# Graph layer with experts on one core: edge groups in reverse order, and expert tiles run between them

### Which function is being tuned?

```python
xn = layernorm(x)
# messages: block-diagonal weight per relation, scaled by the edge's weight, summed at the destination
gnn[dst] += edge_weight * (xn[src] @ blockdiag(W[edge_type]))
# mix: linear attention over all nodes, 8 heads of 32, elu + 1 features
q, k, v = split(xn @ Wqkv.T);  q, k = elu(q) + 1, elu(k) + 1
t  = q @ (k.T @ v) / (q @ sum(k) + eps)          # per head
x1 = layernorm(t + xn) * g1 + b1n
mix = layernorm(gelu(x1 @ W1.T + b1) @ W2.T + b2 + x1) * g2 + b2n
x = x + gnn + mix
# experts: the best 2 of 8 for each node, hidden width 1024
xf = layernorm(x);  top_w, top_i = top_k(xf @ Wg + bg, 2);  w = softmax(top_w)
out = x + sum_e w[e] * (gelu(xf @ EW1[e] + eb1[e]) @ EW2[e] + eb2[e])
```

### What does the change do?

The edge groups are taken from the last to the first, so the node tiles with high numbers are complete first. The ring has eight slots. The key part now goes with 13 groups and the mix with three groups a round, 13 rounds and two more to drain (58 groups up to there, `EARLY`). The value projection of the attention is applied once, after the sum over nodes, and not for each tile; the bias of the second mix product is folded in elsewhere. Four of the five node groups (tiles 20 to 24, 15 to 19, 10 to 14, 5 to 9) are dispatched while edges still run, the fourth of them during the steps; each has a check on the edge bounds, and goes the late way if they don't allow it. From the first three a plan of ten visits is drawn up, each of one expert and 256 rows that are all there. Then come 20 steps, each of one expert tile and two edge groups; padding rows are taken where no visit is left. After the last edge the remaining node group is dispatched, and the experts run over the rows that are left. The one-hots have a lag of one pair in place of two, the pair sums use two PSUM banks in place of four, and it is VectorE and not TensorE that waits for the gather.

```diff
...
-HALF = GT // 2
 NG = -(-E // (GT * P))
-SLOTS = 6
-ROUNDS = NG // SLOTS
...
+BLK = 2
+RB = 3
+VT = 2
+KG = -(-NT // 2)
+ROUNDS = -(-NT // 2)
+EARLY = KG + RB * (ROUNDS + 2)
+STEPS = (NG - EARLY) // BLK
+VISITS = STEPS // VT
+RK = 2
+DISPATCH = ((4, 5), (3, 8), (2, 10), (1, None))
+EARLY_D = len(DISPATCH)
+LAST_D = EARLY_D - 1
+LEAD = 6
+def window_group(d):
+    r = DISPATCH[d][1]
+    return EARLY if r is None else KG + RB * r
+def sent_group(d):
+    r = DISPATCH[d][1]
+    return EARLY + BLK * 5 + 1 + LEAD if r is None else KG + RB * (r + 3) + 1 + 4
+TOTAL = 2 * LG * X
+PAD_ROW = X * CAP
+JUNK = PAD_ROW + P
+SLOT_ROWS = JUNK + (EARLY_D + 1) * 2 * LG * P
 def build(nc, a, out):
     assert X_CUTS[-1] == NT and (NT - 1) * P + LAST_ROWS >= N
...
+            for n in range(STEPS):
+                load_tile(sp.value_load(steprow[0:1, n // VT, n % VT:n % VT + 1], min_val=0, max_val=PAD_ROW), n, 0)
+                if n == 1:
+                    store_group(LAST_D)
+            load_tile(PAD_ROW, STEPS, 0)
...
+            for q in range(NG):
+                if q >= SL:
+                    pool.wait_ge(groups_used, q - SL + 2)
+                for j in range(GT):
+                    c = column(q) + j
+                    pool.indirect_dma_start(
+                        out=ring[:, q % SL, j, :], out_offset=None, in_=y_dram[:, :],
+                        in_offset=bass.IndirectOffsetOnAxis(ap=idx[:, c:c + 1], axis=0))\
+                        .then_inc(gathered[q % SL], 16)
+                for d in range(EARLY_D):
+                    if q == sent_group(d):
+                        scatter(d)
+                if q == window_group(LAST_D) + 3:
+                    deviation(LAST_D)
+                if q == EARLY:
+                    pool.wait_ge(out_started, 32)
+                    pool.wait_ge(out_stored, 16 * LAST_D)
+                n, r = divmod(q - EARLY - LEAD, BLK)
+                if n >= 0 and r == BLK - 1:
+                    add(n)
+            for n in range((NG - EARLY - LEAD) // BLK, STEPS - 1):
+                add(n)
+            cnt = pool.alloc_register("pool_count")
+            pool.load(cnt, latei[0:1, 0:1])
...
+            def add(n):
+                pool.wait_ge(result_ready[0], n + 1 + ONE)
+                if n:
+                    pool.wait_ge(added[0], 16 * n)
+                pool.indirect_dma_start(
+                    out=out[:, :], out_offset=bass.IndirectOffsetOnAxis(ap=toki[:, n % 2:n % 2 + 1], axis=0),
+                    in_=yo[:, n % 2, :], in_offset=None, compute_op=ALU.add).then_inc(added[0], 16)
...
+            def edges(k, slot):
+                b = 2 * (BLK - 1 - k)
+                with pe.Fori(pe.snap(bounds[b], min_val=0, max_val=NT - 1),
+                             pe.snap(bounds[b + 1], min_val=1, max_val=NT)):
+                    p = pe.snap(pair, min_val=0, max_val=NG * NT)
+                    pe.wait_ge(pair_added, p + ONE)
+                    for j in range(GT):
+                        pe.wait_ge(onehot_ready, p * GT + (j + 1))
+                        mm = pe.matmul(banks[:, bass.ds(p % 2, 1), 0:C], oh[:, k % 2, j, :],
+                                       ring[:, slot, j, :] if isinstance(slot, int) else
+                                       ring[:, bass.ds(slot, 1), j, :].rearrange("p o c -> p (o c)"),
+                                       start=(j == 0), stop=(j == GT - 1))
+                        mm.then_inc(pair_done if j == GT - 1 else onehot_used[j], 1)
+                    pe.reg_add(pair, pair, 1)
+            def group(q):
...
+            def summed(t):
+                pe.wait_ge(k_ready, t + 1)
                 for c in range(CC):
-                    last = pe.matmul(p6[:, c * KW:c * KW + P + 1], ks[:, c * P:(c + 1) * P], vs[:, c, :],
-                                     start=False, stop=False, skip_group_check=True)
+                    last = pe.matmul(g_banks[c][:, 0:C + 1], ks[:, t % 2, c * P:(c + 1) * P], xn[:, t, :],
...
+            keys(0)
+            for t in range(NT):
+                if t + 1 < NT:
+                    keys(t + 1)
+                if t % 2 == 0:
+                    group(t // 2)
+                if t == 0:
+                    pe.wait_ge(mask_kept, 1)
+                summed(t)
...
+            for i in range(ROUNDS + 2):
+                stage = [i - r if r is not None else None for _, r in DISPATCH]
...
+                group(KG + RB * i + 1)
...
+            turn(0, 0)
+            for n in range(STEPS):
+                v = n // VT
+                w1, w2 = ew_sets[v % 2]
+                if n % VT == 0:
+                    pe.wait_ge(weights_loaded[v % 2], 32 * (v // 2 + 1))
+                q = EARLY + BLK * n
+                up(n, w1, 0)
+                group(q)
+                if n == 2:
+                    rows_turn(LAST_D, 0)
+                if n == 3:
+                    rows_turn(LAST_D, 2)
+                if n == 4:
+                    gate(LAST_D, xfT_after)
+                if n == 5:
+                    rank(LAST_D)
+                turn(n + 1, 0)
+                group(q + 1)
+                if n == 2:
+                    rows_turn(LAST_D, 1)
+                down(n, w2, 0)
+                if n % VT == VT - 1:
+                    weights_done(v % 2)
+            def late_dispatch(d, b):
+                for k in range(3):
+                    rows_turn(d, k, b)
+                gate(d, xfT_after)
...
+            def edges(q, stored=0):
+                if q % BLK == 0:
+                    dve.load(bounds, ranges[0:1, 2 * (NG - BLK - q):2 * (NG - q)])
+                dve.wait_ge(gathered[q % SL], 16 * GT * (q // SL + 1))
+                alone(dve)
+                b = 2 * (BLK - 1 - q % BLK)
                 dve.reg_mov(used, started)
                 dve.reg_mov(started, pair)
-                with dve.Fori(dve.snap(bounds[2 * s], min_val=0, max_val=NT - 1),
...
+                        dve.wait_ge(pair_done if j == GT - 1 else onehot_used[j], free + 1)
+                        c = column(q) + j
+                        dve.tensor_scalar(oh[:, q % 2, j, :], iota[:, bass.ds(d * P, P)], dstf[:, c:c + 1], ew[:, c:c + 1],
+                                          ALU.is_equal, ALU.mult).then_inc(onehot_ready, 1)
+                    if stored:
+                        dve.wait_ge(out_stored, 16 * stored)
+                        alone(dve)
                     add_pair(p)
...
+            def window(d, g):
+                b = d % 2
+                edges_settled()
+                dve.engine_nop().then_inc(settled, 1)
+                for j in range(LG):
+                    ch_w.step(dve.bn_stats(st3[:, j, :], acc[:, g * LG + j, :]))
+                ch_w.wait(apart=True)
+                for j in range(LG):
+                    ch_w.step(dve.bn_aggr(mv3[:, j, :], st3[:, j, :]))
+                ch_w.wait(apart=True)
+                dve.tensor_scalar(var3, mv3[:, :, 1], EPS_LN, None, ALU.add).then_inc(var_ready, 1)
+                if d >= 2:
...
+                ch.link(dve.tensor_copy(availi[:, :], y_bank[:, TOTAL:TOTAL + X]))
+                ch.link(dve.tensor_scalar(availi[:, :], availi[:, :], (VT * P).bit_length() - 1, None,
+                                          ALU.arith_shift_right))
...
+            for n in range(STEPS):
+                v = n // VT
+                if n % VT == 0:
+                    dve.load(e_regs[v % 2], visite[0:1, v:v + 1])
+                last_e, e = e, dve.snap(e_regs[v % 2], min_val=0, max_val=X - 1) if n % VT == 0 else e
+                q = EARLY + BLK * n
+                if n == 0:
+                    window(LAST_D, DISPATCH[LAST_D][0])
+                edges(q, EARLY_D if n == 0 else 0)
+                if n:
+                    early_result(n - 1, last_e)
+                dve.wait_ge(meta_ready[0], n + (1 + ONE))
+                weight_chosen(ch_m, e, n % 2)
+                edges(q + 1)
+                turned(n + 1, 0)
+                meta_kept(n + 1, (n + 1) % 2, 0)
+                if n == 4:
+                    chosen[LAST_D] = choose_early(LAST_D, DISPATCH[LAST_D][0])
+                if n == 5:
+                    place_early(chosen[LAST_D], LAST_D, DISPATCH[LAST_D][0], turn_bank)
...
+            dve.wait_ge(rows_sent, 16 * 2 * LG * (EARLY_D - 1))
+            base = EARLY_D * D_STEPS
+            cnt = dve.alloc_register("dve_count")
+            dve.load(cnt, latei[0:1, 0:1])
+            LW = 2 * LG + LG + 1
+            with dve.Fori(0, dve.snap(cnt, min_val=1, max_val=NT // LG)) as i:
...
+            ch_p.link(dve.scalar_tensor_tensor(countf, real, float(-P), countf, ALU.mult, ALU.add))
...
```

More of the change, by code:

```diff
@@ new lines, in build @@
+        rs1 = rest.take(2)
+        st2 = rest.take(12).rearrange("p (i s) -> p i s", i=2)
+        mv2 = rest.take(4).rearrange("p (i s) -> p i s", i=2)
+        rs2 = rest.take(2)
+        disp = Space(sb("dispatch", [P, DISP])[:, :], DISP)
```

(188 more changed lines are left out.)

1357 lines of the change are left out of this document (689 added, 668 removed).

### What did one profiled run look like?

One profiled execution on the slowest core, in us unless ns is written; L12 is line 12 of the kernel. 1 busy time (PEld: TensorE's weight loads), 2 busy tenths in 40 slices (PEclk: granted clock), 3 DMA queues, 4 the chain that ended last, 5 costly groups with the idle time before them and its releaser, 6 DMA issues.

```text
span 1107.7 us, 20864 instructions
## 1 busy us (share of the span) xinstructions
PE 921.8 (83%) x5084; PEld 752.9 (68%) x5085; DVE 510.6 (46%) x1797; ACT 350.9 (32%) x806; POOL 550.2 (50%) x582
## 2 busy tenths in 40 slices
PE   4883999877878677887887851999999999999995
PEld 2441655556656565665665751999999999999994
DVE  4751444446667666677777660222222222222221
ACT  2441222213212222222123630334334333443332
POOL 4453777777777777777772574122122212222121
PEclk9999999999899999999999555999999999999998
DMA  8889333333333333333331563232342432422221
GB/s 305 344 335 313 109 105 104 104 104 104 105 104 105 105 104 104 104 104 104 102 105 54 212 222 122 35 105 41 111 109 38 136 88 34 112 36 38 38 34 24
DMA packets 54490, 129.17 MB, mean 117 GB/s; under 512 B 11102, under 2 KB 34142, under 8 KB 49024
## 3 DMA queue, kind: packets, MB, share of 16 engines
q0 software_dynamic: 29200, 65.38, 23.3%
q1 hardware_dynamic: 22128, 44.63, 11.6%
q10 hardware_dynamic: 3136, 18.86, 4.5%
HBM read 84.69 MB, written 44.15 MB: 116 GB/s over the span
## 4 chain that ended last, share of the span: by engine, by line
PE 46%; POOL 28%; issue 14%; DVE 6%; DMA 2%; ACT 2%; DVEq 1%; ACTq 1%; SPq 0%; POOLq 0%
POOL arena L395 27%; PE banks L894 17%; PE banks L887 17%; PE banks L651 4%; PE banks L756 2%; PE banks L641 1%; PE banks L865 1%; DMA ln2b<-in_vecs 1%; DVE st L913 1%; DVE oh L1017 1%; PE banks L836 1%; ACT xnT L439 1%; PE banks L719 0%; DVE arena L1047 0%; SPq L298 0%
## 5 line engine op out<-in xcount | busy, mean ns | idle before, releaser
L395 POOL DMA_INDIRECT arena<-rel_messages,idx x392 | 374.4, 955 | 130.5 <-issue 130.5
L756 PE MATMUL banks<-arena,oh 128*128 128x256 f32 x976 | 248.9, 400 | 84.6 <-DVE oh L1017 39.2
L756 PEld LDWEIGHTS banks<-arena,oh 128*128 128x128 f32 x976 | 182.6, 195 | 150.8 <-issue 129.1
L422 POOL DMA_INDIRECT out<-arena,toki x55 | 85.5, 1554 | 330.5 <-DVEq L1304 324.1
L614 ACT ACTIVATE arena<-banks,eb1T 128x128 f32<-128x128 f32 x440 | 159.8, 368 | 270.3 <-PE banks L887 241.5
L1017 DVE TENSOR_SCALAR oh<-iota,dstf,ew 128x128 f32 x488 | 140.5, 361 | 111.2 <-PE banks L756 59.4
L887 PE MATMUL banks<-arena,xn 128*128 128x128 f32 x992 | 118.4, 277 | 2.4 <-ACT arena L614 1.7
L887 PEld LDWEIGHTS banks<-arena,xn 128*128 128x128 f32 x992 | 117.1, 194 | 4.8 <-ACT arena L614 2.3
L894 PE MATMUL banks<-xn,arena 128*128 128x256 f32 x496 | 112.2, 379 | 0.0
L894 PEld LDWEIGHTS banks<-xn,arena 128*128 128x128 f32 x496 | 91.8, 190 | 11.2
L887 PE MATMUL banks<-arena,xnT 128*128 128x128 f32 x768 | 90.7, 275 | 1.0 <-ACT arena L614 1.0
(11 more groups left out here) (138 smaller groups left out, 945.3 us busy)
## 6 DMA issues: line engine op xcount, KB each, us to landing
rel_messages<-arena SPq DMA_DIRECT2D x24, 1024.0 KB, 4.5
xn<-in_ew ACTq DMA_DIRECT2D x8, 1024.0 KB, 6.0
xnT<-in_ew ACTq DMA_DIRECT2D x8, 1024.0 KB, 7.0
arena<-expert_rows SPq DMA_DIRECT2D x56, 132.0 KB
arena<-rel_messages,idx POOLq DMA_INDIRECT x392, 2.8
out<-acc SPq DMA_DIRECT2D x1, 3200.0 KB, 14.3
acc<-in_x SPq DMA_DIRECT2D x1, 1280.0 KB, 14.6
acc<-in_x SPq DMA_DIRECT2D x1, 1152.0 KB, 8.6
```

Source lines behind the costliest of these rows:

```text
L395: pool.indirect_dma_start(out=ring[:, s, j, :], out_offset=None, in_=y_dram[:, :], in_offset=bass.IndirectOffsetOnAxis(ap=idx[:, c:c + 1], ...
L422: pool.indirect_dma_start(out=out[:, :], out_offset=bass.IndirectOffsetOnAxis(ap=toki[:, 0:1], axis=0), in_=yo, in_offset=None, compute_op ...
L756: mm = pe.matmul(pg[:, bass.ds(p % 4, 1), 0:C], oh[:, s % 2, j, :], ring[:, s, j, :], start=(j == 0), stop=(j == GT - 1))
```

### How long did it take before?

| what | value |
|---|---|
| time, median of 3 runs | 1112.68 us (1111.34 to 1112.86) |
| the profiled execution's own time | 1109.44 us |
| its span | 1107.7 us |
| TensorE (PE) busy | 921.8 us, 83% |
| GpSimd (POOL) busy | 550.2 us, 50% |
| VectorE (DVE) busy | 510.6 us, 46% |
| ScalarE (ACT) busy | 350.9 us, 32% |
| mean granted TensorE clock | 0.948 |
| chain that ended last, by engine | PE 46%, POOL 28%, issue 14%, DVE 6% |

### Faster or slower?

New time over old: 0.9834, so faster.

The kernel after takes 1094.17 us (median of 4 runs, 1093.37 to 1096.28) against 1112.77 us before: ratio 0.9834, 95% interval 0.9813 to 0.9855. It is faster by 18.6 us, where 83 us had been forecast, and lies above the range of 988 to 1072 us. The profiled execution took 1096.28 us, its span is 1094.5 us.

A forecast was written before the change was run, and what follows sets the result against it. GpSimd and TensorE were to limit the mixing in lock-step, TensorE the steps and last tiles. Start 110, keys 88, mixing 262, steps 266, last dispatch 40 and 35 tiles 266 gave 1032 us; predicted 1030 us, range 988 to 1072.

The forecast's parts named there:

- the mixing term: Mixing stretch, 45 edge groups: TensorE and GpSimd near their limit in lock-step, about 17.5 us a round, 262 us with three dispatches.
- The edge groups had been taken as all alike: Edge products on TensorE throughout: every edge group counted at the average 248.9/98, 2.54 us in the mixing sum.
- The start and the keys: Messages up to 110 us, then 25 key tiles over 13 edge groups, 50 + 33 us of TensorE, estimated 88 us.
- The steps: 20 expert tiles under the last 40 gathers: TensorE sets the pace, 13.3 us each with in-order waits, 266 us.
- The risk of padding: Steps: some spent on padding if three node groups don't fill ten visits of 256 rows, 15 us a visit.
- The last dispatch: After the last edge: one node group dispatched, scatter and counts in series, about 40 us.
- the remaining 34 tiles: Expert tiles at the end: forecast as 35 tiles at 7.6 us, 266 us.
- No tile goes away, so the gain is idle time that gets filled: Whole kernel: no tile and no gather goes away, so the gain is TensorE idle time that gets filled.
- The rival named in the forecast: Mix rounds and steps: engines wait in order, one group of lag, two PSUM banks; 20 and 16 us, about 1125 us.
- The clock: Start of the last expert tiles: smaller risk of a low granted clock, 0.50 around the dispatch before.

### Why was the prediction wrong in size, and right in direction?

**The main cause.** The change makes the kernel faster by 18.6 us and not by the 83 us forecast, because the three early dispatches are not free in the mixing rounds. With the dispatches taken out of those rounds, the 45 edge groups of the mixing took 265.0 us in place of 317.5 us: 52.5 us go to them. Of these, 33.9 us are idle time of TensorE, whose waits for one-hots are 86.5 us with the dispatches and 52.4 us without, and 18.6 us are its busy time. VectorE makes the statistics, centering, choice and slots in order with the one-hots that TensorE needs for every edge group, so TensorE stands for up to 10.9 us at a time, against 5.4 us without the dispatches. Two more runs tie it to VectorE's order: with the statistics and centering made three times, 19.9 us of added work, the kernel took 1113.9 us, 19.7 us more; with the same work moved behind one edge group it took 1087.3 us, 6.9 us less. The rival, GpSimd's waits and scatters, was tried by itself: with the scatters three groups later GpSimd waited 25 us less for the rows' slots from the dispatches and 25.5 us more for a free place in the ring of gathered groups, and the time stayed, 1095.2 us. How the 33.9 us divide among the parts of a dispatch is not shown: VectorE's busy time in the stretch is 30.9 us higher with the dispatches and its own idle time 21.6 us.

**The step that failed** is the mixing term: "about 17.5 us, 262 us with the dispatches of three node groups"; the stretch took 317.5 us. The 17.5 us a round fits rounds without dispatch (17.7 us measured with the dispatches taken out); 15 of them already make 262 us, so the dispatches had been put down at nothing. That came from a count of two engines, TensorE and GpSimd. VectorE, at 138.6 us of 200 before, was left out of the round's balance, though it had to do the same mix for three groups instead of six, plus the dispatches. In the kernel after it is busy 231.8 of 317.5 us there, the most of any engine. Its sum alone would not have shown the loss, as 231.8 us over 15 rounds are 15.5 us a round; its place ahead of the one-hots makes the difference.

That 17.5 us came so near for plain rounds is in part luck. The forecast had TensorE and GpSimd both near their limit, and it is TensorE and VectorE that keep each other waiting: with the dispatches taken out, 52.4 of TensorE's 55.0 us of idle time were waits for one-hots, while GpSimd stood for 44.6 us because its ring was full.

**The edge groups had been taken as all alike**, 2.54 us each (248.9 / 98). An edge group costs TensorE by the node tiles that it touches, 2.04 us for each pair of group and tile (248.9 / 122), and the reversed order puts the groups with two tiles first. By its rows (eight a pair) the trace has 19 pairs in the 13 groups of the keys, 59 in the 45 of the mixing, 44 in the 40 of the steps. Estimated from 2.04 us a pair, that is 6 us more than forecast in the keys, 6 us more in the mixing, and 12 us less in the steps.

**The start and the keys** were a little dearer: the first key product came at 114.5 us against 110 (113.8 us before, so this is no effect of the change), and the key stretch took 95.3 us against 88. Its edge products took 38.0 us, where 13 average groups had been put at 33 us, and its first edge group is late: VectorE makes the checks on the edge bounds ahead of the first one-hots, and the first attention sum comes at 126.3 us, 11.8 us after the first key product. The late group is the same mechanism as in the mixing, once and small.

**The steps had been forecast slightly too dear.** TensorE was to set the pace at 12.5 us of work and 13.3 us a step, with GpSimd at some 12 us. The down products of the first and the last step lie 230.1 us apart, 12.1 us a step, and the whole stretch of 20 steps took 255.7 us with a slow first step, against 266 us. The 12.5 us of work were too much, by the edge groups above, and so was the surcharge for waits: between those two down products TensorE is busy 221.5 us, 11.7 us a step. It sets the pace, but by little. GpSimd does not stop either: from 640 to 760 us its gathers and scattered adds (92.7 us) and the 0.3 us ahead of each of the 90 fill the whole 120 us, 12.0 us a step. So both engines are at their limit there, and by this count a faster TensorE alone would gain little; no run tries it. The risk of padding did not come about: 20 early and 34 late tiles make 54, the number that the reference's own choice of experts needs, so all 20 steps had real rows. Before there were 55 tiles; the kernel after also masks the 75 padding rows of the last node tile, and that this is the reason is likely and was not tried.

**The last dispatch** took 39.4 us against 40, and the remaining 34 tiles 272.1 us, 8.0 us each with the start of the first and the end of the last one, against 35 tiles at 7.6 us, 266 us. **Together**, 4.5 us at the start, 7.3 in the keys, 55.5 in the mixing and 6.1 in the last tiles came on top, and 10.3 in the steps and 0.6 in the last dispatch came off, so that 62.5 us of the sum were missed and 55.5 of them in the term that failed.

**"No tile goes away, so the gain is idle time that gets filled" was wrong.** TensorE's idle time rose, from 185.9 to 212.7 us, and its busy time fell by 40.0 us: the key and value projection went from 47.6 to 26.5 us, a bias product of 17.9 us is gone, and the gate products went from 22.1 to 13.6 us, since most of them now run at the full clock (60 of the 100 rows at a mean of 252 ns, against 361 ns before); the attention sum, now 257 columns wide, went the other way, from 16.9 to 26.0 us. One expert tile went away too. The idle time that the steps save is spent again in the mixing rounds, which have 45 edge groups where they had 74 before (98 less 24).

**The rival named in the forecast**, lock-step in order with rounds of 20 us and steps of 16 us and a time of 1125 us, had the right place in the rounds and the wrong reason for their length. The mean round was 21.2 us (317.5 / 15), but rounds without dispatch stay at 17.7 us, and the steps at 12.1 us, with the same lag of one pair and the same two banks.

**The clock** had been named as a small risk for the last tiles. There it came, at a granted clock of 0.51 ahead of them: the first tile's 32 rows of up products took 6.75 us, where they take 3.73 us in the steps. It struck in the mixing as well. The granted clock was 0.88 in the mixing with the dispatches and 0.94 without. After the 10.9 us stand four edge products (eight rows of the trace) took 3.50 us, where they take 1.99 us in the last group of the same stretch. TensorE's busy time in the stretch is 18.6 us higher with the dispatches. Its lines, which count overlaps twice and add up to 21.4 us, have 14.5 us for the dispatches' own products and 6.9 us for products that both kernels make in the same number, so about a third is the clock. The Trainium skill, "TensorE: Matmul & The Clock Gate", section "What's actually happening", names the two levels, 1.2 GHz after idling and 2.4 GHz under load; the trace agrees, with the granted clock at 0.50 to 0.51 around the late dispatches of both kernels and with the products after the stand at little more than half speed.

### What carries over to other kernels?

Before work is moved under another stretch, make the balance of every engine of that stretch, not only of the two that the page shows as limiting. That is not enough by itself, so also lay out the order in which each one serves the engine that must not stand. Work that is small by its busy time can cost its full length if it stands on an in-order engine ahead of what a busier engine waits for; put it behind an item that gives the other engine something to do, and keep each piece short. An engine that waits long for others, as GpSimd here, is only a cause if somebody waits for it: postpone it alone and see whether the time or only the place of its wait changes.

### What did the runs show of the hardware?

- An early dispatch is dear on its own: three of them, with nothing else beside them, took 86.4 us up to the first expert tile, with TensorE busy 24.4 us and a granted clock of 0.52. Inside the mixing they cost 52.5 us. So the overlap hid about 34 us, an estimate from the two stretches; the whole kernel was 28 us longer with the dispatches set apart.
- A stand of TensorE is paid twice, by its length and by the low clock behind it, and in these rows the second price hardly grows with the length. The 6.58 us added to one stand of TensorE (10.90 to 17.48 us) were followed by products at the same low clock (3.78 us for four products against 3.50 us), so the second cost had been paid already at 10.9 us; a stand of 6.46 us was followed by 3.73 us as well.
- The Trainium skill, "Perfetto Trace Analysis", section "Optimizing Scalar/DVE Operations", says that breaking up instructions may help where VectorE isn't saturated but causes bubbles elsewhere. No run here broke up an instruction. The nearest is the run with the statistics moved behind one edge group, and it agrees in kind: VectorE is busy 73% of the mixing in the kernel after, and the same instructions, spread differently, gave 6.9 us.
- GpSimd issued an indirect scatter of 128 rows in 0.97 us with 0.30 us between two of them, so ten of them take 12.7 us of its time. In the last dispatch they run from 804.4 to 816.9 us with nothing beside them, and TensorE's wait for the first rows, 16.7 us, ends behind them at 822.4 us.
